# Expert stage of a routed feed-forward: the activated rows are transposed by two transposing transfers per tile instead of by TensorE

## The chip, the cores and the metric

The kernel runs on one core of one Trainium2 chip. The metric is the device time of one execution in microseconds (us). The profiler's trace is of one such execution.

## What is computed

16 signals of 4000 samples are cut into 250 tokens each, embedded, passed through one attention layer, and then through a transformer layer whose feed-forward part is routed: each of the 4000 token rows goes to its 2 best of 8 experts. The change is in that last part alone:

```
g = einsum('td,edf->etf', flat, Wg)      # 256 -> 512, eight experts
u = einsum('td,edf->etf', flat, Wu)
a = silu(g) * u
o = einsum('etf,efd->etd', a, Wd)        # 512 -> 256
moe_out = einsum('te,etd->td', w, o)     # w: the weights of the 2 chosen experts
```

Every product is made with float16 halves: a value is split into a high part (its float16) and a low part (what is left, as float16), and high x high, high x low and low x high are added up in PSUM.

## The kernel before

Everything is written out by hand: each engine has its own program, and semaphores are the only order between engines. The first stages (embedding, attention, routing) run to about 640 us. There the routed rows are written to `x_rows` in DRAM, sorted by expert. The expert stage, which follows, runs over 70 tiles of 128 rows; the steps of tiles 0 to 5 are partly woven into the end of the stage ahead of it. For tile i of expert e:

- SyncE's queue loads the rows (`load_rows`, `m_load`, L492) and their weights and scales (L494).
- TensorE transposes the rows (`m_transpose_x`, L857), VectorE splits them (`m_copy_x`, L1708 and L1710) into `xTh` and `xTl`.
- TensorE multiplies by the gate and the up weights (`m_up`, L869, six matmuls of 512 columns each for `G` and for `U`).
- ScalarE makes silu of G (`m_silu`, L1183), VectorE multiplies it by U (`m_gate`, L1716) into the float32 rows `ga`, of which there are two buffers.
- TensorE transposes `ga` in four pieces into two PSUM banks (`m_transpose_a`, L877). ScalarE copies each bank as float16 into `gaTh` (its `m_copy_a`, L1188) and VectorE subtracts that from the bank into `gaTl` (its `m_copy_a`, L1723).
- TensorE multiplies by the down weights (`m_down`, L885, twelve matmuls of 256 columns), ScalarE scales the result by the routing weight (`m_out`, L1199), and GpSimd adds it to the rows of `h2_rows` in DRAM by an indirect transfer (`m_scatter`, L2017), behind a small instruction that takes its waits (`take_wait`, L1887).

TensorE's order for one tile step is: down of tile i-1, G of tile i+1, transposes of `ga` of tile i, transposes of x of tile i+2, U of tile i+1, down of tile i. ScalarE's order is: copies of tile i, silu of tile i+1, out of tile i. VectorE's order is: subtractions of tile i, copies of x of tile i+2, gate of tile i+1. All queues run strictly in order. After the last tile, the sums are read back, clipped, added and written out (L555, L1875, L1876, L1286).

Of the kernel before, what the change touches and what calls it, by code (L numbers as in the profile page):

```python
# [29 lines left out]
D, MID = 256, 1024  # L30
# [3 lines left out]
NE, F, TOPK = 8, 512, 2  # L34
FC = F // 128
# [65 lines left out]
def build(nc, x, tWh, tbh, tWo, tbo, tWr, tbr, aWq, abq, aWk, abk, aWv, abv, ln1, ln2, fWq, fWk, fWv, fWo,  # L101
# [9 lines left out]
    with ctx:  # L111
# [164 lines left out]
        EARLY_BUFFERS, LATE_BUFFERS = Carve(FREE_B), Carve(FREE_Z)  # L276
# [3 lines left out]
        gs = EARLY_BUFFERS((F,))  # L280
        ga = [LATE_BUFFERS((F,)) for _ in range(2)]
        gaTh, gaTl = LATE_BUFFERS((FC, 128), f16), LATE_BUFFERS((FC, 128), f16)
# [44 lines left out]
        m_dve m_counts m_maps m_zero m_fill m_x0 m_x1 m_xT_ps0 m_xT_ps1 m_xT_high m_xT m_g_ps m_u_ps m_silu m_a m_aT_ps m_aT_high  # L327
        m_aT m_y_ps m_y m_meta0 m_meta1 m_meta2 m_meta3 m_gate m_sc0 m_sc1
        f_dve f_out f_st f_h0 f_h1 f_h2 f_h3 f_h4 f_h5 f_h6 f_h7"""
# [229 lines left out]
        def _(pe):  # L559
# [292 lines left out]
            G, U, XT, AT, Y = 1, 2, 5, (7, 6), 4  # L852
# [21 lines left out]
            def m_transpose_a(i, par):  # L874
                pe.wait_ge(s["m_a"], i + 1)
                for c in range(FC):
                    last = tr(bank(AT[c // 2], (2, 128))[:, c % 2], ga[par][:, 128 * c:128 * (c + 1)], ident)  # L877
                last.then_inc(s["m_aT_ps"], 1)

            def m_down(i, e):  # L880
                pe.wait_ge(s["m_aT"], i + 1)
                pe.wait_ge(s["m_y"], i + 1)
                for c in range(FC):
                    for n, (ap, wp) in enumerate(((gaTh, WDH), (gaTh, WDL), (gaTl, WDH))):
                        last = mm(bank(Y, (D,)), ap[:, c], flat(wp[:, ds(e, 1), c, :]),  # L885
                                  start=(c == 0 and n == 0), stop=(c == FC - 1 and n == 2))
                last.then_inc(s["m_y_ps"], 1)
# [4 lines left out]
            def m_first_half(i, par, use, e):  # L892

                m_up(i, par, e, 0)
                if later(i):
                    m_transpose_a(i - 1, 1 - par)
# [24 lines left out]
            def m_early_a(c, i):  # L921
                if final(c):
                    m_transpose_a(i, i % 2)

            def step(m1, k0, k1, k2, k3):
# [22 lines left out]
                m_early_a(m1, 0)  # L948
# [44 lines left out]
            def m_four_steps(j, last=False, known=None):  # L993
# [3 lines left out]
                for k in range(1, 5):  # L997
                    m_down(4 * j + (k - 1), e[k - 1])
# [12 lines left out]
            m_down(TILES - 2, expert(TILES - 2))  # L1011
            m_transpose_a(TILES - 1, 1)
            m_down(TILES - 1, expert(TILES - 1))
# [3 lines left out]
        def _(act):  # L1017
# [167 lines left out]
            def m_copy_a(i):  # L1185
# [870 lines left out]
```

## Time and profile before

| | |
|---|---|
| median of 3 runs | 1010.64 us (1010.56 to 1012.95) |
| profiled execution, its own time | 1006.78 us |
| its span in the trace | 1005.0 us |
| TensorE busy | 904.3 us, 90% of the span |
| VectorE busy | 695.5 us, 69% |
| ScalarE busy | 528.0 us, 53% |
| GpSimd busy | 332.4 us, 33% |

The trace shows start and length of every instruction and what ended the idle time ahead of it. An engine's busy share over the whole span mixes stages; for this change only the stretch from about 640 to 975 us matters. Starts of back-to-back matmuls lie closer together than their lengths, since they are pipelined; the chain of work that ended last gives the time that each group really takes.

### The profile page before, as it was taken

Reading aid. Unit: us, or ns where it says so; the run is one execution under the profiler, and the core shown is the slowest. Engines: PE = TensorE matmul, PEld = TensorE weight load, DVE = VectorE, ACT = ScalarE, POOL = GpSimd, SP = SyncE. Lnnn points to the kernel's source line nnn. Section 1 sums busy time; section 2 is a strip of 40 time slices with the busy share of each in tenths; the row PEclk is TensorE's granted clock in tenths of the full one; section 3 lists DMA queues with packets and bytes.
Section 4 is the critical chain, followed back from the end, with each engine's and each line's share of the span. In section 5 each row is a group of like instructions: output and inputs, shape, how many; then the busy total and the mean of one; then the engine's idle time right before and its main releaser. Section 6 shows DMA issues by size and latency. Waiting matters only on the chain.

```text
span 1005.0 us, 22354 instructions
## 1 busy us (share of the span) xinstructions
PE 904.3 (90%) x6397; PEld 590.7 (59%) x6398; DVE 695.5 (69%) x1928; ACT 528.0 (53%) x1153; POOL 332.4 (33%) x519
## 2 busy tenths in 40 slices
PE   7999965799999999999999978789999999999950
PEld 2787843556666666666656644456666666666630
DVE  6789734789999999999989877645444444545426
ACT  3877713367767666666676755533333333333320
POOL 1000002225444445554444342443333434333330
PEclk7999977799999999999999989999999999999985
DMA  6322100001001111110100224243333343333339
GB/s 162 112 84 78 50 1 0 2 2 34 27 25 29 29 32 32 32 29 25 27 27 26 72 73 127 77 93 60 58 56 62 54 64 54 60 57 60 58 47 312
DMA packets 67928, 58.00 MB, mean 58 GB/s; under 512 B 25245, under 2 KB 59583, under 8 KB 67888
## 3 DMA queue, kind: packets, MB, share of 16 engines
q1 hardware_dynamic: 43016, 33.47, 12.6%
q0 software_dynamic: 18416, 17.96, 11.0%
q10 hardware_dynamic: 6456, 6.06, 1.8%
q8 instruction: 22, 0.36, 0.1%
q14 instruction: 18, 0.15, 0.0%
HBM read 29.70 MB, written 27.18 MB: 57 GB/s over the span
## 4 chain that ended last, share of the span: by engine, by line
PE 76%; DVE 8%; DMA 5%; ACT 4%; issue 3%; SPq 1%; POOL 1%; POOLq 0%; DVEq 0%; ACTq 0%
PE bank L869 16%; PE bank L885 8%; PE bank L608 7%; PE bank L648 4%; PE bank L756 4%; PE bank L721 3%; PE bank L794 3%; PE bank L752 3%; PE bank L778 3%; PE bank L877 3%; PE bank L781 3%; PE bank L819 3%; PE bank L674 2%; DMA h_rows<-pool 2%; PE bank L803 2%
## 5 line engine op out<-in xcount | busy, mean ns | idle before, releaser
L869 PE MATMUL bank<-WH,pool 128*128 x560 | 190.7, 381 | 2.9 <-DVE pool L1710 2.9
L1723 DVE TENSOR_TENSOR pool<-bank,pool 128x256 f16<-128x256 f32 x140 | 52.9, 419 | 163.2 <-ACT pool L1188 153.7
L1584 DVE TENSOR_REDUCE pool<-bank 125x4 f32<-125x500 f32 x192 | 125.1, 673 | 12.8 <-PE bank L756 6.5
L2017 POOL DMA_INDIRECT h_rows<-pool x70 | 108.8, 1554 | 23.6 <-issue 22.5
L1139 ACT ACTIVATE pool<-bank 125x500 f32<-125x500 f32 x192 | 106.6, 614 | 8.5 <-PE bank L781 8.2
L885 PE MATMUL bank<-pool 128*128 x840 | 104.9, 274 | 4.0 <-DVE pool L1723 3.1
L869 PE MATMUL bank<-WL,pool 128*128 x280 | 106.7, 381 | 0.0
L1199 ACT ACTIVATE pool<-bank,pool 128x256 f32<-128x256 f32 x70 | 33.3, 475 | 128.4 <-PE bank L885 128.4
L885 PEld LDWEIGHTS bank<-pool 128*128 128x128 f16 x840 | 75.8, 97 | 37.6 <-issue 25.2
L1892 POOL TENSOR_TENSOR pool<-pool,mhalf 125x2 f32<-125x2 f32 x32 | 27.7, 864 | 209.7 <-DVE pool L1467 209.7
L1887 POOL TENSOR_TENSOR gate_p<-mhalf 1x1 f32<-1x1 f32 x134 | 27.3, 204 | 195.7 <-DMA h_rows<-pool 131.6
L608 PE MATMUL bank<-pool 128*128 128x256 f16 x768 | 90.9, 275 | 0.6 <-DVE pool L1409 0.5
L1188 ACT ACTIVATE pool<-bank 128x256 f16<-128x256 f32 x140 | 46.1, 381 | 80.5 <-PE bank L877 80.5
L869 PEld LDWEIGHTS bank<-WH,pool 128*128 128x128 f16 x560 | 55.0, 98 | 54.6 <-issue 2.9
L1970 POOL DMA_INDIRECT x_rows<-pool x64 | 79.0, 1234 | 20.0 <-issue 20.0
L608 PEld LDWEIGHTS bank<-pool 128*128 128x128 f16 x768 | 75.3, 99 | 14.4 <-DVE pool L1409 1.1
L756 PE MATMUL bank<-pool 128*128 128x250 f16 x384 | 74.5, 275 | 3.6 <-ACT pool L1130 2.0
L781 PE MATMUL bank<-pool 128*128 128x500 f16 x192 | 71.7, 387 | 1.4 <-ACT pool L1139 1.3
L1076 ACT ACTIVATE pool<-bank,bqk 128x250 f16<-128x250 f32 x64 | 26.5, 466 | 68.8 <-PE bank L648 68.8
L756 PEld LDWEIGHTS bank<-pool 128*128 128x128 f16 x384 | 36.6, 99 | 39.9 <-ACT pool L1130 15.7
L1409 DVE TENSOR_TENSOR pool<-pool 128x500 f16<-128x500 f32 x64 | 42.2, 675 | 18.2 <-ACT pool L1040 17.9
L778 PE MATMUL bank<-maskkb,identb 125*128 125x500 bf16 x128 | 49.6, 388 | 5.7 <-DMA pool<-pool 3.2
(277 smaller groups left out, 2006.4 us busy)
## 6 DMA issues: line engine op xcount, KB each, us to landing
pool<-x_rows SPq DMA_DIRECT2D x70, 128.0 KB, 2.2
pool<-in_L_ffn_Wg SPq DMA_DIRECT2D x16, 256.0 KB, 2.7
pool<-in_L_ffn_Wu SPq DMA_DIRECT2D x16, 256.0 KB, 3.0
pool<-in_L_ffn_Wd SPq DMA_DIRECT2D x8, 512.0 KB, 5.2
h_rows<-pool SPq DMA_DIRECT2D x16, 250.0 KB
pool<-h_rows SPq DMA_DIRECT2D x8, 448.0 KB
out<-pool ACTq DMA_DIRECT2D x8, 448.0 KB
x_rows<-pool SPq DMA_DIRECT2D x9, 134.0 KB, 3.1
```

What stands on the lines that cost most here:

```text
L608: mm(o, hp[par][:, at:at + FULL], wp[:, m, :], start=(m == 0 and n == 0), stop=False)
L756: last = mm(o[:, j], QTs[:, (2 * two + j) * QT + t], KTs[:, g * QT + k:(g + 2) * QT:QT, 0:T], start=(t != k), stop=True, skip_group_check= ...
L778: mm(o, identb[0:T, :], maskkb[0:T, :].unsqueeze(1).to_broadcast([T, REP, T]), start=True, stop=False)
L781: mm(o, KTs[:, ORDER.index(g) * QT + k], QTs[:, pair * QT + t:(pair + REP) * QT:QT, 0:T], start=(t != k), stop=True).then_inc(s["b_st_ps"], 1)
L869: last = mm(bank((G, U)[which], (F,)), xp[:, c], flat(wp[:, ds(e, 1), c, F * which:F * (which + 1)]), start=(c == 0 and n == 0), stop=(c = ...
L885: last = mm(bank(Y, (D,)), ap[:, c], flat(wp[:, ds(e, 1), c, :]), start=(c == 0 and n == 0), stop=(c == FC - 1 and n == 2))
L1139: A(PT[n // NKV % 2][0:T, n % NKV], bank(RING[n % 2], (REP * T,), parts=T), ACT.Exp, scale=float(HD) ** -0.5).then_inc(s["b_exp"], 1)
L1188: A(gaTh[:, 2 * n:2 * n + 2], bank((7, 6)[n], (2, 128)), ACT.Copy).then_inc(s["m_aT_high"], 1)
L1584: V.tensor_reduce(heads_, bank(RING[n % 2], (2, 2, T), parts=T), AX.X, ALU.max).then_inc(s["b_s_max"], 1)
L1723: last = V.tensor_tensor(gaTl[:, half], bank((7, 6)[n], (2, 128)), gaTh[:, half], ALU.subtract)
L1970: P.indirect_dma_start(out=x_rows, out_offset=bass.IndirectOffsetOnAxis(ap=dnow[0:T, k, t:t + 1], axis=0), in_=h2[0:T, t], in_offset=None) ...
L2017: P.indirect_dma_start(out=h2_rows, out_offset=bass.IndirectOffsetOnAxis(ap=meta_of(i, k).bitcast(i32)[:, NE:NE + 1], axis=0), in_=yo[par] ...
```

## The change

`m_transpose_a` is gone from TensorE, and with it the two PSUM banks that it wrote. ScalarE now casts `ga` itself, all 512 columns in SBUF, into a new float16 buffer `gah` (`m_high`), and VectorE subtracts it from `ga` into `gal` (`m_low`). ScalarE's queue then issues one transposing transfer from `gah` to `gaTh` and one from `gal` to `gaTl`, 128x512 float16 each, from SBUF to SBUF. Each is preceded by a copy of one element that takes its waits (`take_wait`). `gaTh` and `gaTl` have two buffers now, `gah` and `gal` one each. `m_down` waits for the first transfer, does its eight matmuls with the high part, waits for the second, and does the four with the low part.

```diff
-            def m_transpose_a(i, par):
-                pe.wait_ge(s["m_a"], i + 1)
-                for c in range(FC):
-                    last = tr(bank(AT[c // 2], (2, 128))[:, c % 2], ga[par][:, 128 * c:128 * (c + 1)], ident)
-                last.then_inc(s["m_aT_ps"], 1)
-
-            def m_down(i, e):
-                pe.wait_ge(s["m_aT"], i + 1)
+            def m_down(i, par, e):
+                pe.wait_ge(s["m_aTh"], i * 16 + 16)
                 pe.wait_ge(s["m_y"], i + 1)
                 for c in range(FC):
-                    for n, (ap, wp) in enumerate(((gaTh, WDH), (gaTh, WDL), (gaTl, WDH))):
-                        last = mm(bank(Y, (D,)), ap[:, c], flat(wp[:, ds(e, 1), c, :]),
-                                  start=(c == 0 and n == 0), stop=(c == FC - 1 and n == 2))
+                    for n, wp in enumerate((WDH, WDL)):
+                        mm(bank(Y, (D,)), gaTh[par][:, c], flat(wp[:, ds(e, 1), c, :]), start=(c == 0 and n == 0), stop=False)
+                pe.wait_ge(s["m_aTl"], i * 16 + 16)
+                for c in range(FC):
+                    last = mm(bank(Y, (D,)), gaTl[par][:, c], flat(WDH[:, ds(e, 1), c, :]), start=False, stop=(c == FC - 1))
                 last.then_inc(s["m_y_ps"], 1)
...
-            def m_copy_a(i):
-                act.wait_ge(s["m_aT_ps"], i + 1)
-                for n in range(2):
-                    A(gaTh[:, 2 * n:2 * n + 2], bank((7, 6)[n], (2, 128)), ACT.Copy).then_inc(s["m_aT_high"], 1)
+            def take_wait(word):
+                A(gate_v[:, word:word + 1], asc[0:1, 0:1], ACT.Copy)
+
+            def m_high(i, par):
+                act.wait_ge(s["m_a"], i + 1)
+                if later(i):
+                    act.wait_ge(s["m_aTh"], i * 16)
+                A(gah, ga[par], ACT.Copy).then_inc(s["m_gah"], 1)
+                act.wait_ge(s["m_gah"], i + 1)
+                if later(i, 1):
+                    act.wait_ge(s["m_y_ps"], i - 1)
+                take_wait(0)
+                act.dma_start_transpose(gaTh[par], gah).then_inc(s["m_aTh"], 16)
+
+            def m_low(i, par):
+                act.wait_ge(s["m_gal"], i + 1)
+                take_wait(1)
+                act.dma_start_transpose(gaTl[par], gal).then_inc(s["m_aTl"], 16)
...
-            def m_copy_a(i):
-                for n in range(2):
-                    dve.wait_ge(s["m_aT_high"], i * 2 + (n + 1))
-                    half = slice(2 * n, 2 * n + 2)
-                    last = V.tensor_tensor(gaTl[:, half], bank((7, 6)[n], (2, 128)), gaTh[:, half], ALU.subtract)
-                last.then_inc(s["m_aT"], 1)
+            def m_low(i, par):
+                dve.wait_ge(s["m_gah"], i + 1)
+                if later(i):
+                    dve.wait_ge(s["m_aTl"], i * 16)
+                V.tensor_tensor(gal, ga[par], gah, ALU.subtract).then_inc(s["m_gal"], 1)
```

ScalarE's queue near the end of the expert stage, the rows of one tile and the row ahead of them (a row is a line, an operation, what it writes and reads, its shape, and the semaphores that it waits for). Before:

```order
L1199 ACTIVATE pool<-bank,pool 128x256
...
L1188 ACTIVATE pool<-bank 128x256 [waits m_aT_ps]
L1188 ACTIVATE pool<-bank 128x256
L1183 ACTIVATE pool<-bank,pool 128x512 [waits m_a,m_g_ps,m_meta1]
L1194 TENSOR_LOAD tiles
L1194 ISA x2
L1199 ISA [waits m_sc0,m_meta0,m_y_ps]
L1199 ACTIVATE pool<-bank,pool 128x256
```

The same place now:

```order
L1202 ACTIVATE pool<-bank,pool 128x256
...
L1181 ACTIVATE pool<-pool 128x512 [waits m_aTh,m_a]
L1175 ACTIVATE gate_v<-asc 1x1 [waits m_y_ps,m_gah]
L1186 DMA_TRANSPOSE pool<-pool 128x4x128
L1175 ACTIVATE gate_v<-asc 1x1 [waits m_gal]
L1191 DMA_TRANSPOSE pool<-pool 128x4x128
L1172 ACTIVATE pool<-bank,pool 128x512 [waits m_a,m_g_ps,m_meta1]
L1197 TENSOR_LOAD tiles
L1197 ISA x2
L1202 ISA [waits m_sc0,m_meta0,m_y_ps]
L1202 ACTIVATE pool<-bank,pool 128x256
```

Between the out of one tile (L1199, now L1202) and the silu of the tile after the next (L1183, now L1172) there stood two copies out of PSUM; there now stand one cast, two copies of one element and two transfers.

TensorE's queue at the same stage, from U of one tile to the down matmuls. Before, with the transposes of `ga` ahead of U:

```order
L877 MATMUL bank<-C,pool 128x128 [waits m_a]
L877 MATMUL bank<-C,pool 128x128 x3
L869 ISA [waits m_a]
L869 MATMUL bank<-WH,pool 128x512
...
L885 ISA [waits m_y,m_aT]
L885 MATMUL bank<-pool 128x256
```

Now:

```order
L870 ISA [waits m_a]
L870 MATMUL bank<-WH,pool 128x512
...
L880 ISA [waits m_y,m_aTh]
L880 MATMUL bank<-pool 128x256
...
L883 MATMUL bank<-pool 128x256 [waits m_aTl]
L883 MATMUL bank<-pool 128x256 x3
```

The four transposes (L877) are gone. The one wait for both halves in front of the down matmuls became two, the second in front of the last four.

## Rows read from the trace of the kernel before

**Rows 1.** The page's first part: busy time, share of the span, instructions.

```profile
PE 904.3 (90%) x6397; PEld 590.7 (59%) x6398; DVE 695.5 (69%) x1928; ACT 528.0 (53%) x1153; POOL 332.4 (33%) x519
```

**Rows 2.** Stretches: length; busy time of PE, PEld, DVE, ACT, POOL; clock; DMA.

```profile
700.00:750.00 50.00, 49.86 (x329) 32.04 (x327) 23.86 (x55) 18.37 (x43) 19.10 (x22) 1.00 0.38 58
645.00:650.00 5.00, 2.95 (x23) 1.93 (x24) 4.55 (x23) 1.81 (x3) 1.89 (x3) 1.00 0.23 70
180.00:190.00 10.00, 8.01 (x45) 5.86 (x44) 7.11 (x18) 4.29 (x8) 2.56 (x8) 0.56 0.01 2
```

**Rows 3.** The chain that ended last, one tile step: start us, us, what.

```profile
703.75 1.29 PE bank L869 x6
705.04 0.44 PE bank L877 x4
705.48 0.22 PE bank L857 x2
705.70 1.29 PE bank L869 x6
706.99 1.33 PE bank L885 x12
```

**Rows 4.** Groups of instructions, 650 to 950 us: busy, mean ns, idle before.

```profile
L1723 DVE TENSOR_TENSOR pool<-bank,pool 128x256 f16<-128x256 f32 x128 | 48.4, 419 | 152.0 <-ACT pool L1188 142.5 <-issue 9.5
L1716 DVE SCALAR_TENSOR_TENSOR pool<-bank,pool 128x512 f32<-128x512 f32 x64 | 47.5, 742 | 0.5 <-PE bank L869 0.5
L1183 ACT ACTIVATE pool<-bank,pool 128x512 f32<-128x512 f32 x64 | 44.3, 693 | 0.0
```

**Rows 5.** The timeline of one tile's down and out, 762 to 764 us.

```profile
762.16 1.50 PE L885 MATMUL bank<-pool 128*128 x12
...
763.50 0.38 PE L869 MATMUL bank<-WH,pool 128*128 x1
...
763.88 0.47 ACT L1199 ACTIVATE pool<-bank,pool 128x256 f32<-128x256 f32 x1 [1.79 <-PE bank L885]
```

**Rows 6.** Groups by form, whole span: SBUF operands on ScalarE and VectorE.

```profile
L1156 ACT ACTIVATE pool<-pool 125x256 f32<-125x256 f32 x32 | 13.0, 413 | 3.2 <-DVE pool L1656 3.2
L1176 ACT ACTIVATE pool<-pool 128x1024 f16<-128x1024 f32 x8 | 8.3, 1056 | 9.8 <-DMA pool<-in_L_ffn_Wd 9.8
L1212 ACT ACTIVATE pool<-asc 128x2 f32<-128x2 f32 x1 | 0.2, 203 | 0.0
L1573 DVE TENSOR_TENSOR pool<-pool 125x512 f16<-125x512 f32 x16 | 10.9, 684 | 0.0
```

**Rows 7.** DMA issues: queue, count, KB each, median us from issue to landing.

```profile
pool<-x_rows SPq DMA_DIRECT2D x70, 128.0 KB, 2.2
...
pool<-x_rows SPq DMA_DIRECT2D x70, 6.0 KB, 1.7
h_rows<-pool POOLq DMA_INDIRECT x70, 3.9
...
pool<-H ACTq DMA_DIRECT2D x3, 40.0 KB, 2.8
```

**Rows 8.** How long issuing one transfer holds its queue: ns, minimum, median, maximum.

```profile
L492 SPq DMA_DIRECT2D pool<-x_rows x64: 337/338/362, 662.8 to 955.2; - x64
...
L1286 ACTq DMA_DIRECT2D out<-pool x16: 324/922/1881, 983.7 to 1001.3; - x16
...
L2017 POOL DMA_INDIRECT h_rows<-pool x70: 1552/1553/1647, 654.0 to 973.3; - x70
```

**Rows 9.** The chain that ended last, at the last tiles.

```profile
964.03 3.74 DMA h_rows<-pool
...
968.65 3.79 DMA h_rows<-pool
972.67 0.18 POOL gate_p L1887
```

**Rows 10.** The timeline, the last two downs and the last out.

```profile
965.24 1.50 PE L885 MATMUL bank<-pool 128*128 x12
...
968.56 1.57 PE L885 MATMUL bank<-pool 128*128 x12 [1.38 <-DVE pool L1723]
...
970.27 0.48 ACT L1199 ACTIVATE pool<-bank,pool 128x256 f32<-128x256 f32 x1 [2.37 <-PE bank L885]
```

More of the change, by code:

```diff
@@ L280, in build @@
         gs = EARLY_BUFFERS((F,))
+        gaTh, gaTl = ([LATE_BUFFERS((FC, 128), f16) for _ in range(2)] for _ in range(2))
         ga = [LATE_BUFFERS((F,)) for _ in range(2)]
-        gaTh, gaTl = LATE_BUFFERS((FC, 128), f16), LATE_BUFFERS((FC, 128), f16)
+        gah, gal = LATE_BUFFERS((F,), f16), LATE_BUFFERS((F,), f16)
         yo = [LATE_BUFFERS((D,)) for _ in range(2)]
@@ L326, in build @@
         b_lg_ps b_lmx b_lexp b_both b_cnt_ps b_dest b_scat b_h2_free
-        m_dve m_counts m_maps m_zero m_fill m_x0 m_x1 m_xT_ps0 m_xT_ps1 m_xT_high m_xT m_g_ps m_u_ps m_silu m_a m_aT_ps m_aT_high
-        m_aT m_y_ps m_y m_meta0 m_meta1 m_meta2 m_meta3 m_gate m_sc0 m_sc1
-        f_dve f_out f_st f_h0 f_h1 f_h2 f_h3 f_h4 f_h5 f_h6 f_h7"""
+        m_dve m_counts m_maps m_zero m_fill m_x0 m_x1 m_xT_ps0 m_xT_ps1 m_xT_high m_xT m_g_ps m_u_ps m_silu m_a m_aTl m_gah
+        m_aTh m_y_ps m_y m_meta0 m_meta1 m_meta2 m_meta3 m_gate m_sc0 m_sc1
+        m_gal f_out f_st f_h0 f_h1 f_h2 f_h3 f_h4 f_h5 f_h6 f_h7"""
         s = {n: sem(n) for n in names.split()}
@@ L894, in m_first_half @@
                 m_up(i, par, e, 0)
-                if later(i):
-                    m_transpose_a(i - 1, 1 - par)
                 if use is not None:
@@ L947, in step @@
                 c_output(m1, 0)
-                m_early_a(m1, 0)
                 m_early_up(m1, 1, 0, 0)
@@ L1010, in _ @@
             m_four_steps((TILES - 2) // 4 - 1, last=True)
-            m_down(TILES - 2, expert(TILES - 2))
-            m_transpose_a(TILES - 1, 1)
-            m_down(TILES - 1, expert(TILES - 1))
+            m_down(TILES - 2, 0, expert(TILES - 2))
+            m_down(TILES - 1, 1, expert(TILES - 1))
         @block.scalar
@@ L1204, in m_early_silu, with m_early_high, m_early_low @@
                     m_silu(i, i, 0)
-            def m_early_a(c, i):
+            def m_early_high(c, i):
                 if final(c):
-                    m_copy_a(i)
+                    m_high(i, i)
+            def m_early_low(c, i):
+                if final(c):
+                    m_low(i, i)
             def m_table(c):
@@ L1225, in step @@
                 a_bias(k3, 1)
-                m_early_a(k0, 0)
+                m_early_high(k0, 0)
                 c_squares(k0)
@@ L1231, in step @@
                 c_copy_h2(k0)
+                m_early_low(k0, 0)
                 m_early_silu(k0, 1)
@@ L1266, in m_four_steps @@
                     if not (isinstance(i, int) and i == 0):
-                        m_copy_a(i)
+                        m_high(i, k % 2)
+                        m_low(i, k % 2)
                         m_silu(i + 1, (k + 1) % 4, j + (k + 1) // 4)
@@ L1275, in _ @@
                 m_four_steps(j)
-            m_copy_a(TILES - 2)
+            m_high(TILES - 2, 0)
+            m_low(TILES - 2, 0)
             m_silu(TILES - 1, 1, TILES // 4)
             m_out(TILES - 2, 0, TILES // 4)
-            m_copy_a(TILES - 1)
+            m_high(TILES - 1, 1)
+            m_low(TILES - 1, 1)
             m_out(TILES - 1, 1, TILES // 4)
@@ L1748, in m_early_a @@
                 if final(c):
-                    m_copy_a(i)
+                    m_low(i, i)
                     V.memset(zer[:, 0:ID], 0.0)
@@ L1855, in m_four_steps @@
                         continue
-                    m_copy_a(i - 1)
+                    m_low(i - 1, (k - 1) % 2)
                     m_copy_x((k + 1) % 2, 2 * j + (k + 1) // 2 + 1, i + 1)
@@ L1865, in _ @@
                 m_four_steps(j)
-            m_copy_a(TILES - 2)
+            m_low(TILES - 2, 0)
             m_gate(TILES - 1, 1, TILES // 4)
-            m_copy_a(TILES - 1)
+            m_low(TILES - 1, 1)
             for i in range(NPAIR):
-                ch = Chain(dve, s["f_dve"], i, 1)
+                ch = Chain(dve, s["m_dve"], 24 + i, 1)
                 h = flat(hsum[i][0:T])
```

9 lines of the change are left out of this document (3 added, 6 removed).

## Prediction

> **What bounds the kernel now.** I read the busy shares first: TensorE works 90% of the span, no other engine more than 69% [rows 1]. A share over the whole span says nothing of one stage, so I read the stretches next: from 700 to 750 us TensorE is busy 49.86 of 50 us at full clock, the other engines less than half [rows 2]. The chain of work that ended last gives the true length of a tile step there: 1.29 (G) + 0.44 (transposes of `ga`) + 0.22 (transposes of x) + 1.29 (U) + 1.33 (down) = 4.57 us, all TensorE [rows 3]. The groups of the stage say the same from the other side: VectorE's subtraction stood idle 152 us waiting for ScalarE [rows 4], which cost nothing. So a step is bound by the sum of TensorE's groups, and everything else has slack inside it.
>
> **What is removed.** Four transposes per tile, 0.44 us of the 4.57 [rows 3]. If nothing else came to bind, a step would be 4.13 us. ScalarE loses two copies out of PSUM and VectorE two subtractions of 256 columns (419 ns each [rows 4]); neither engine was on the path.
>
> **What is added, as a chain.** The old order was loose, since TensorE itself made the transposes between G and U. The new one passes through three other parties, and its start is fixed by ScalarE's order: the cast of tile i stands behind the out of tile i-1, which waits for the down of tile i-1. Let 0 be the moment at which TensorE goes from down of tile i-1 to G of tile i+1 (763.50 in [rows 5]).
>
> - Out of tile i-1 starts at 0.38 and takes 0.47 [rows 5]: ends at 0.85.
> - The cast, 128x512 from SBUF to SBUF. No such row exists. On ScalarE 256 columns from SBUF take 413 ns and 1024 take 1056 [rows 6], so by the line between them 0.63: ends at 1.48.
> - The copy of one element, 0.20 (the nearest is the 128x2 row [rows 6]), and a few hundredths for its semaphore: the first transfer is issued at 1.75.
> - VectorE's subtraction, 0.68 by the 125x512 row on SBUF operands [rows 6], ends at about 2.2, so it is hidden if issuing the first transfer holds ScalarE's queue for over 0.25 us.
> - **The hold** of the queue by a transposing transfer: the trace has none. Plain loads of 128 rows hold SyncE's queue 0.34, the stores of 112 partitions by 4 pieces on ScalarE's own queue 0.92, the indirect transfer GpSimd's 1.55 [rows 8]. The source here is 128 partitions by 4 blocks, which is most like the stores: I take 1.0, with 0.34 and 1.55 as ends. With another 0.20 for the second element copy, the second transfer is issued at 2.95.
> - **The landing** of such a transfer after its issue: 1.7 for 6 KB and 2.2 for the same 128 KB as a plain load, 2.8 for 40 KB from SBUF to SBUF on ScalarE's own queue, 3.9 for the indirect one [rows 7]. I take 2.6, between the row of the same size and the row of the same path, with 1.7 and 3.9 as ends.
> - The high half has landed at 4.35, the low half at 5.55. From an event to the start of its waiter I take 0.2 (down ends at 763.66, out starts at 763.88 [rows 5]). TensorE has done G, x and U by 2.80 and then waits 1.75 us; the eight high matmuls (8/12 of 1.33, 0.89) run from 4.55 to 5.44; after another pause the four low ones (0.44) run from 5.75 to 6.19.
>
> That is the next zero, so a step becomes 6.2 us in place of 4.57, 1.6 more, though TensorE has less to do. The loop closes only through out, cast, transfer and down. ScalarE's remaining order fits inside: behind the second hold (3.95) silu of tile i+1 ends at 4.64 (0.693 [rows 4]), the gate at about 5.5 (0.742 [rows 4]), before the next cast needs it at 7.05. VectorE's copies of x now wait behind the new subtraction until 2.2, and are needed only at 6.2.
>
> A rule of the Trainium skill bears on the landing. "Advanced Engine Details and Errata", section "X-Bar Transpose (TRN2)", says that such transfers are as fast as regular ones. By it the landing would be the 2.2 of the plain load, the step 5.8, and the time about 1096; no row of before shows a transposing transfer, so the trace is silent on it.
>
> **The sum.** Some 67 steps at 1.63 us: +109. At the end, before, the last down starts 3.32 after the one ahead of it, and the last out is done by 970.75 while its scatter is taken only at 972.67, behind the scatter ahead of it [rows 9, 10]; now the last step costs a whole loop, some 2.9 more than 3.32, and the lag of 1.9 behind the scatters goes, since they get 6.2 us each and need some 4.6 (964.03 to 968.65 [rows 9]): +1. In the woven tiles 0 to 5 two holds of 1.0 lie ahead of ScalarE's other work: +2. Together +112 us on the profiled execution's 1006.8, 1119; its time lies 3.9 below the median of the runs, so I give 1122 for the median. A measurement of this kernel can tell about 0.3% (3 us) from no change.
>
> **The ends of the unknown costs.** With hold 0.34 and landing 1.7, the second transfer is issued at 2.4 (VectorE's subtraction decides now), the high half is used from 3.65 to 4.54 and the step ends at 4.98: +27 us, 1038. So even the cheapest rows make it slower. With 1.55 and 3.9 the second is issued at 3.5 and lands at 7.4, the step is 8.04: +232, 1245. With what I hold likely (hold 0.6 to 1.3, landing 2.2 to 3.2) the step is 5.4 to 7.1, 1068 to 1182.
>
> **The rivals.**
> - **The transfers are hidden anyway, and it gets faster.** For it: TensorE is what bounds the stage [rows 3], and 0.44 us of its work goes. The step is 4.13 only if the low half lands by 3.5, that is 1.1 us after its earliest issue at 2.4; it equals the old 4.57 if it lands within 1.5. The quickest landing in any row is 1.7 [rows 7]. At 4.13 it would be 67 x 0.44 = 29 less, 981; and the scatters, 4.6 apart where they follow each other [rows 9], would probably hold it near the old time. Chance 0.02, half of it within 0.3%.
> - **Cheap transfers**: close to the lower end above, 1030 to 1068. Chance 0.06.
> - **The transposing itself is slow**, and the second transfer queues behind the first on the DMA engines. If one takes as long as the indirect one (3.9) and all beyond the 1.7 of the smallest transfer is engine work, 2.2, the low half lands no earlier than 1.75 + 3.9 + 2.2 = 7.85, the step is 8.5, and the time 1010 + 263 = 1274. Against it: the engines are busy only 0.38 in this stage [rows 2]. Chance 0.09. The Trainium skill, in "VectorE: DVE Perf Modes", section "The three transpose paths", speaks for this one. It gives 1309 ns for a 128x128 block by DMA against 390 ns on TensorE, and advises TensorE. Four blocks one after another would be an estimated 5.2 us a transfer and a step of some 12.9; the four transposes on TensorE cost 0.44 in this trace, far below the page's figure, so I don't take its other one for the price either.
> - **TensorE's clock falls.** It will wait a third of each step. At the lower level the groups double: G, x and U 5.6, down 2.66, a step of 8.3 in which the transfers are hidden, +247 us if all tiles run so (1258), about 1190 if half do. For it: a stretch at 0.56 of the clock with TensorE busy 8.01 of 10 us [rows 2]. Against it: 645 to 650 us, busy 2.95 of 5 and clock still 1.00 [rows 2]; my step has 4.13 of 6.2 busy and its longest pause is 1.75 us. Chance 0.10.
>
> **How the numbers follow.** The forecast's own case (1068 to 1182) has 0.73. The range reaches from 1060 to 1210: it leaves out the hidden and most of the cheap case, the slow transposing and the fully slow clock, together about 0.2. Faster by over 0.3%: 0.01; within 0.3%: 0.01; slower: 0.98.
>
> **What would show it.** In the chain of work that ended last the expert stage should no longer be TensorE alone: out, cast, the transfer and down should alternate. TensorE should wait for transfers before the first and the ninth down matmul, 1.75 and 0.3 us. The transfers should hold ScalarE's queue about 1.0 and land after 2.6. The clock should stay at 1.00, the scatters should wait for ScalarE alone, and everything up to 630 us should be unchanged. I am wrong if TensorE waits for silu or the gate (then the hold is far longer than 1.55), if the second transfer lands much later after its issue than the first, or if the clock column falls.

## The result

The changed kernel takes 1151.03 us (median of 4 runs, 1150.14 to 1154.63) against 1010.6 for the kernel before (4 runs, 1007.79 to 1012.95): 1.1398 times as long, 95% interval 1.1360 to 1.1436. The forecast was 1122, range 1060 to 1210. The profiled execution has a span of 1149.0 us, against 1005.0.

The page of the changed kernel, its parts on busy time and on the chain that ended last:

```profile
PE 928.3 (81%) x6117; PEld 570.6 (50%) x6118; DVE 697.7 (61%) x1858; ACT 555.1 (48%) x1223; POOL 339.4 (30%) x519
...
PE 48%; DMA 23%; ACT 8%; DVE 8%; issue 6%; ACTq 5%; SPq 1%; POOL 0%; POOLq 0%; DVEq 0%
```

TensorE ran 280 matmuls fewer than in [rows 1], the 280 transposes, and its share fell from 90% to 81%. Its busy time rose all the same, by 24 us (the mean length of a gate or up matmul went from 381 to 401 ns): a matmul's length counts for more when it is not pipelined behind another or runs at the lower clock, so busy time is no measure of the work. In the chain 23% is now DMA. One tile step of that chain, start and length in us, to be held against [rows 3]:

```profile
762.77 0.06 ACT pool L1202
...
763.14 0.63 ACT pool L1181
763.80 0.20 ACT gate_v L1175
764.00 1.01 ACTq L1186
...
765.08 3.53 DMA pool<-pool
...
768.65 0.62 PE bank L883 x4
```

Out (L1202), cast (L1181), the first transfer's hold of ScalarE's queue (0.20 and 1.01), the second transfer until it has landed (3.53), the last four down matmuls. Of TensorE's work only those four are left in the chain of this step. The same step in the timeline, and a later one, only the transfers, the scatters and the down matmuls:

```profile
762.39 0.38 PE L870 MATMUL bank<-WH,pool 128*128 x1
...
763.80 1.21 ACTq L1186 DMA_TRANSPOSE pool<-pool  x1
...
764.23 1.78 POOL L2027 DMA_INDIRECT h_rows<-pool  x1 [0.47 <-issue]
765.08 1.26 ACTq L1191 DMA_TRANSPOSE pool<-pool  x1
766.26 1.19 PE L880 MATMUL bank<-pool 128*128 x8 [0.90 <-DMA pool<-pool]
768.65 0.61 PE L883 MATMUL bank<-pool 128*128 x4 [1.20 <-DMA pool<-pool]
769.10 0.38 PE L870 MATMUL bank<-WH,pool 128*128 x1
...
783.19 1.56 POOL L2027 DMA_INDIRECT h_rows<-pool  x1 [0.16 <-issue]
783.53 1.21 ACTq L1186 DMA_TRANSPOSE pool<-pool  x1
...
787.25 1.58 PE L880 MATMUL bank<-pool 128*128 x8 [2.29 <-DMA pool<-pool]
```

The step from 762.39 to 769.10 is 6.71 us. TensorE waits 0.90 for the first transfer and 1.20 for the second. Where the scatter (L2027) is issued between the two transfers, it is the second that lands late (765.08 to 768.65); where it is issued 0.34 ahead of the first, that one does too (783.53 to 787.25, against 2.46 in the step of 763.80). Over the 52 steps from 700 to 1050 us this is regular. In 26 the scatter is issued 0.4 behind the first transfer, and from issue to use the first takes 2.46 and the second 3.54 on average; in 13 it is issued 0.1 ahead, and they take 2.53 and 3.09; in 13 it is issued 0.2 to 0.4 ahead, and the first takes 3.74, so that the low matmuls follow the high ones without a wait.

How long issuing a transfer holds the queue (ns, minimum, median, maximum) and how long it takes to land, first and second transfer, 680 to 1080 us:

```profile
L1186 ACTq DMA_TRANSPOSE pool<-pool x60: 1205/1208/1222, 684.8 to 1079.0; - x60
...
DMA to landing us min/median/max: 2.3/2.3/3.8
```

```profile
L1191 ACTq DMA_TRANSPOSE pool<-pool x60: 1261/1271/1353, 679.9 to 1073.5; - x60
...
DMA to landing us min/median/max: 2.5/3.1/3.6
```

The stretches, with the columns of [rows 2] (length; busy time of PE, PEld, DVE, ACT, POOL; clock; DMA):

```profile
700.00:750.00 50.00, 35.74 (x198) 19.71 (x198) 16.16 (x29) 15.94 (x38) 12.87 (x14) 0.97 0.44 78
700.00:1050.00 350.00, 256.39 (x1359) 138.39 (x1358) 115.49 (x209) 110.21 (x261) 96.50 (x104) 0.94 0.44 79
784.00:788.00 4.00, 1.71 (x11) 0.82 (x10) 1.73 (x4) 0.89 (x2) 0.75 (x1) 0.96 0.63 109
788.00:792.00 4.00, 4.00 (x17) 2.20 (x16) 0.69 (x1) 1.19 (x3) 0.83 (x2) 0.61 0.15 34
```

Every engine is now idle for a good part of the stage. The granted clock, 1.00 before, falls to the lower level (1.2 in place of 2.4 GHz) in 12 short stretches between 700 and 1050 us: here for most of 788 to 792, after four microseconds in which TensorE was busy 1.71.

**Where the 144 us of the two spans are.** The first and the last out (L1199, now L1202) bound the stage. The first is 5.3 later (647.2, now 652.5); the step behind it is 12.6 in place of 8.4, 4.1 more; the 68 steps after that take 451.4 in place of 314.6, which is 6.64 a step against 4.63 and 136.8 more; from the last out to the end there are 32.5 us in place of 34.7, 2.2 less. The sum is 144.0.

```profile
L1202 ACT ACTIVATE pool<-bank,pool x70: 473/473/475, 652.5 to 1116.5; 128x256 f32<-128x256 f32 x70
```

### The profile page after: what moved, and what is told of

Read it like the earlier page. It is cut to its first block, busy times and chain, and to the rows that moved or that the text cites. A ratio compares the mean times of both kernels' runs of the same rounds, so it can differ in the third digit from the quotient of the medians.

```text
span 1149.0 us, 22079 instructions
## 1 busy us (share of the span) xinstructions
PE 928.3 (81%) x6117; PEld 570.6 (50%) x6118; DVE 697.7 (61%) x1858; ACT 555.1 (48%) x1223; POOL 339.4 (30%) x519
## 4 chain that ended last, share of the span: by engine, by line
PE 48%; DMA 23%; ACT 8%; DVE 8%; issue 6%; ACTq 5%; SPq 1%; POOL 0%; POOLq 0%; DVEq 0%
DMA pool<-pool 19%; PE bank L609 6%; ACTq L1186 4%; PE bank L883 4%; PE bank L649 4%; PE bank L757 4%; ACT pool L1181 4%; PE bank L722 3%; PE bank L795 3%; PE bank L753 3%; PE bank L779 3%; PE bank L782 2%; PE bank L820 2%; PE bank L880 2%; PE bank L675 2%
## 5 line engine op out<-in xcount | busy, mean ns | idle before, releaser
L870 PE MATMUL bank<-WH,pool 128*128 x560 | 201.2, 401 | 1.1 <-DVE pool L1721 1.1
L1734 DVE TENSOR_TENSOR pool<-pool 128x512 f16<-128x512 f32 x70 | 48.5, 692 | 166.2 <-ACT pool L1181 166.2
L880 PE MATMUL bank<-pool 128*128 x560 | 87.5, 294 | 75.4 <-DMA pool<-pool 75.3
L1595 DVE TENSOR_REDUCE pool<-bank 125x4 f32<-125x500 f32 x192 | 125.1, 674 | 12.6 <-PE bank L757 6.5
L1727 DVE SCALAR_TENSOR_TENSOR pool<-bank,pool 128x512 f32<-128x512 f32 x70 | 52.5, 751 | 129.6 <-ACT pool L1172 129.5
L2027 POOL DMA_INDIRECT h_rows<-pool x70 | 115.8, 1654 | 21.1 <-issue 20.6
L880 PEld LDWEIGHTS bank<-pool 128*128 128x128 f16 x560 | 55.2, 99 | 124.7 <-issue 104.4
L870 PE MATMUL bank<-WL,pool 128*128 x280 | 112.3, 401 | 0.0
L1202 ACT ACTIVATE pool<-bank,pool 128x256 f32<-128x256 f32 x70 | 33.1, 473 | 152.5 <-PE bank L883 152.5
L883 PE MATMUL bank<-pool 128*128 x280 | 49.2, 305 | 53.9 <-DMA pool<-pool 53.7
L1172 ACT ACTIVATE pool<-bank,pool 128x512 f32<-128x512 f32 x70 | 48.1, 687 | 91.1 <-issue 91.1
L870 PEld LDWEIGHTS bank<-WH,pool 128*128 128x128 f16 x560 | 58.0, 104 | 59.9 <-issue 14.1
L1980 POOL DMA_INDIRECT x_rows<-pool x64 | 78.9, 1233 | 20.1 <-issue 20.1
L609 PEld LDWEIGHTS bank<-pool 128*128 128x128 f16 x768 | 75.2, 99 | 14.5 <-DVE pool L1420 1.3
L1175 ACT ACTIVATE gate_v<-asc 1x1 f32<-1x1 f32 x140 | 28.3, 202 | 79.0 <-DVE pool L1734 75.5
L883 PEld LDWEIGHTS bank<-pool 128*128 128x128 f16 x280 | 25.4, 107 | 68.9 <-DMA pool<-pool 64.8
```

What stands on the lines that cost most here:

```text
L609: mm(o, hp[par][:, at:at + FULL], wp[:, m, :], start=(m == 0 and n == 0), stop=False)
L870: last = mm(bank((G, U)[which], (F,)), xp[:, c], flat(wp[:, ds(e, 1), c, F * which:F * (which + 1)]), start=(c == 0 and n == 0), stop=(c = ...
L880: mm(bank(Y, (D,)), gaTh[par][:, c], flat(wp[:, ds(e, 1), c, :]), start=(c == 0 and n == 0), stop=False)
L883: last = mm(bank(Y, (D,)), gaTl[par][:, c], flat(WDH[:, ds(e, 1), c, :]), start=False, stop=(c == FC - 1))
L1595: V.tensor_reduce(heads_, bank(RING[n % 2], (2, 2, T), parts=T), AX.X, ALU.max).then_inc(s["b_s_max"], 1)
L1727: V.scalar_tensor_tensor(ga[k % 2], bank(2, (F,)), meta_of(i, k)[:, RA - D:RA - D + 1], gs, ALU.mult, ALU.mult).then_inc(s["m_a"], 1)
```

## The experiments

Two accounts of the surplus over the forecast. **A:** the chain out, cast, hold, hold, landing is what binds, and the second transfer lands late because the scatter of the tile before is under way. **B:** the second transfer lands late because it queues behind the first, or because transposing itself is slow. Steps below are means from the first to the last out: 69 steps, so 4.68 before and 6.72 in the changed kernel. Each kernel is the changed one with the edit shown, of which only the telling lines are printed; intervals stand where a kernel was timed in several rounds. Where none stands (2, 3, 4, 6, 7, 11 and 12) the time is that of one run; the runs of one kernel lie within about 0.5% of each other here.

**1. Cast ahead of out.** ScalarE's order becomes cast and transfers of tile i, out of tile i-1, silu of tile i+1; only the start of the chain is moved.

```diff
+                        m_out(i - 1, (k - 1) % 4, j - (k == 0), e)
                         ... (silu of the next tile)
-                        m_out(i, k, j, e)
```

> Cast, both transfers of tile i, then the out of tile i-1, then silu: the loop through out and down is cut, nothing else moves. My theory: the step of 6.6 us is a chain of latencies behind the out. With the cast behind the gate instead, a tile takes from the end of its U: 0.95 (gate) + 1.94 (to the second issue) + 2.5 to 3.1 (landing) + 0.5, over two steps with 2.8 us of TensorE between, so 4.4 to 4.9 a step; but ScalarE's own queue (two holds of 1.2 and 1.3, cast 0.65, out, silu, register load) adds up to about 4.9, which then binds: 67 x 1.7 less, about 1040 us. Rival (the transfers are slow by themselves, the DMA engines bind): the step stays near 6.5, 1140 to 1150 us. Rival (the hold alone binds ScalarE): same as mine in time, but then ScalarE's queue would already be full in the changed kernel, which it isn't.

Measured: 1118.06 us (1115.57 to 1119.02), 1.1071 times the kernel before [1.1043, 1.1098]; step 6.16. Faster by 33 us than the changed kernel, where 110 were expected. Its timeline:

```profile
801.84 0.47 ACT L1202 ACTIVATE pool<-bank,pool 128x256 f32<-128x256 f32 x1 [2.09 <-issue]
...
802.46 1.19 PE L880 MATMUL bank<-pool 128*128 x8 [1.79 <-ACT pool L1202]
...
802.93 0.75 DVE L1727 SCALAR_TENSOR_TENSOR pool<-bank,pool 128x512 f32<-128x512 f32 x1 [2.63 <-ACT pool L1172]
...
803.80 0.63 ACT L1181 ACTIVATE pool<-pool 128x512 f16<-128x512 f32 x1 [0.90 <-DVE pool L1727]
```

The late thing is now ScalarE itself. Out stands behind both holds and a register load, and starts 1.0 after the second hold has ended (issued at 799.56, held 1.27; out at 801.84), the down matmuls wait for out to free their PSUM bank, and the next cast waits with ScalarE idle for the gate, which waits for silu. The loop closes in ScalarE's queue and that wait: 803.80 to the next cast at 809.91 is 6.1.

**2. The high transfer alone.** The low one is left out, and the last four matmuls read the high half.

```diff
-                pe.wait_ge(s["m_aTl"], i * 16 + 16)
...
-                act.dma_start_transpose(gaTl[par], gal).then_inc(s["m_aTl"], 16)
```

> The second transfer is left out; the four low matmuls read the high half, so the low part of the activations is not in the result. VectorE still subtracts. My theory: the first transfer is issued 1.4 us after G starts, lands 2.3 later, then twelve matmuls: a step of 5.2 us, 95 us less than the changed kernel, about 1055. Rival (the first transfer and the rest of the chain carry the loss, the second is hidden): 1140 or more.

Measured: 1097.25 us, step 5.99. The second transfer is worth 54 us, not the 95 expected, and one transfer by itself still lands late where the scatter was issued just ahead of it (scatter at 803.62, transfer at 803.75, its first matmul at 807.06). There is no second transfer here, so that delay is not one of queueing behind another transfer. By itself it does not single out the scatter either, since a load of rows is issued at 804.15, beside the transfer; experiment 3 does.

**3. The scatter cut to 16 rows.**

```diff
-...bitcast(i32)[:, NE:NE + 1], axis=0), in_=yo[par], ...
+...bitcast(i32)[0:16, NE:NE + 1], axis=0), in_=yo[par][0:16], ...
```

> Each scatter adds only the first 16 of its 128 rows, so most rows are left out of the sum. If the second transfer lands late because it shares the DMA engines with the scatter that GpSimd issues half a microsecond after it is free (theory A), its landing falls from a median of 3.1 to about 2.5 and the step from 6.6 to about 6.0: 1105 to 1115 us. If it lands late because it queues behind the first transfer (theory B), landing and time stay: 1145 to 1151 us.

Measured: 1098.10 us, step 6.00. The second transfer:

```profile
L1191 ACTq DMA_TRANSPOSE pool<-pool x65: 1259/1262/1352, 683.8 to 1060.1; - x65
...
DMA to landing us min/median/max: 2.4/2.5/2.8
```

It still follows 1.27 behind the first, and now lands in 2.5 in place of 3.1, never over 2.8. From its issue to the first of the low matmuls it is 2.74 on average from 700 to 1050 us; in the changed kernel it was 3.48. A holds, B's queueing falls. 53 us of the 140 belong to the scatter's rows.

What the two share is seen in the DMA column of the stretches (the mean busy share of the core's 16 DMA engines; where it comes out a little above 1 it is read as full). The changed kernel: the first transfer of a tile by itself, then the second transfer beside the scatter, then both transfers beside the scatter issued ahead of them:

```profile
764.80:765.80 1.00, 0.56 (x3) 0.07 (x1) 0.54 (x2) 0.20 (x1) 1.00 (x1) 1.00 0.58 131
766.30:767.80 1.50, 1.15 (x8) 0.72 (x8) 0.51 (x1) 0.69 (x1) 0.00 (x0) 1.00 1.10 167
785.03:787.03 2.00, 0.00 (x0) 0.00 (x0) 0.00 (x0) 0.69 (x1) 0.00 (x0) 1.00 1.01 153
```

One transfer keeps the engines 0.58 busy for a microsecond. With the scatter beside it they are full for 1.5 to 2 us, and with the scatter of 16 rows they are 0.87 busy in the same place (803.11 to 804.11). Other steps show the same shares (1.07 to 1.12 in eight steps, 0.82 to 0.87 in five). So transfer and scatter together ask for more than the engines give at that moment.

**4. One transfer of 128x1024 for both halves.**

```diff
-                act.dma_start_transpose(gaTh[par], gah).then_inc(s["m_aTh"], 16)
...
-                act.dma_start_transpose(gaTl[par], gal).then_inc(s["m_aTl"], 16)
+                act.dma_start_transpose(gaT[par], gahl).then_inc(s["m_aTl"], 16)
```

> High and low halves lie side by side and go in one transfer of 128x1024, issued when VectorE has subtracted (1.6 us after the cast starts, 0.35 before the second one now). If a transfer costs mostly a fixed latency, it lands after 2.5 to 3.0 and the twelve matmuls run together: step 6.5 to 6.9, about the same time as the changed kernel, 1140 to 1165, with 1.3 us less of hold per tile. If the cost goes with the size, it lands after 4.6 or more and the step is over 8: above 1240 us.

Measured: 1242.20 us, step 7.99; clock 0.908 over the span, 0.935 in the changed kernel.

```profile
L1190 ACTq DMA_TRANSPOSE pool<-pool x50: 1247/1251/1338, 683.6 to 1075.0; - x50
...
DMA to landing us min/median/max: 3.3/3.7/4.2
```

The hold is that of a transfer of half the size, so a hold is paid by the transfer and not by the byte. Over the whole span the quickest landing was 2.8, 0.5 above the 2.3 of half the size. The time is that of the expectation's slower case, but its reason (a landing of 4.6 or more, the cost going with the size) is not what came: the landing of 3.7 lies between the two cases. High and low matmuls both wait for it, in place of 2.3 for the high ones, and the transfer starts behind the subtraction (cast 801.54, issue 803.17). TensorE waits 172.6 us for it in 680 to 1180. The lower clock has a part in it too, which isn't separated.

**5. Three spare matmuls ahead of each tile's down wait,** 512 columns each, to keep TensorE's pauses short.

```diff
+WARM_DOWN = 3
...
+                if WARM_DOWN and not (isinstance(i, int) and i < 6):
+                    keep_warm(WARM_DOWN)
```

> Three spare matmuls of 512 columns (0.65 us) stand in front of every down's first wait from tile 6 on, where TensorE waits 0.9 us or more for the first transfer. The changed kernel's clock falls to half 14 times in the stage for 3.4 us each; its steps are 6.57 in the median and 6.72 in the mean. My theory: the dips come from TensorE's waits and cost the difference between mean and median step, some 10 us: about 1140 us with a clock of 1.00 in the stage. Rival (the dips cost nothing, since the transfers bind): 1150, same as the changed kernel. Rival (the spare matmuls delay the down): up to 1190.

Measured: 1145.17 us (1145.03 to 1148.06), 1.1345 [1.1318, 1.1372].

```profile
700.00:1050.00 350.00, 276.52 (x1537) 147.95 (x1536) 116.72 (x212) 111.89 (x265) 98.30 (x106) 1.00 0.45 80
```

The clock is back at 1.00 and some 6 us are gained, net of what the spare matmuls may cost. That is 0.5%, and the two intervals overlap, so the size is uncertain; the falls of the clock are a small part of the loss at most.

**6. Out behind silu.** ScalarE: cast and transfers of tile i, silu of tile i+1, out of tile i-1 (the lines of experiment 1 in another order).

```diff
                         ... (silu of the next tile)
-                        m_out(i, k, j, e)
+                        m_out(i - 1, (k - 1) % 4, j - (k == 0), e)
```

> As e1_cast_first, with silu of tile i+1 ahead of the out of tile i-1 on ScalarE's queue. In e1 ScalarE's own loop bound: cast 0.66, holds 1.27 and 1.27, register load 1.0, out 0.37, silu 0.7, then 0.85 idle until the gate is done, 6.1 in all. Now the register load and the out lie beside the gate: 5.3 a step, about 1065 us. Rival (the DMA engines or the landing bind at about 6, not ScalarE's queue): 1110 to 1120 as e1.

Measured: 1077.53 us, step 5.53.

```profile
801.30 0.63 ACT L1181 ACTIVATE pool<-pool 128x512 f16<-128x512 f32 x1 [1.46 <-DVE pool L1727]
...
801.97 1.28 ACTq L1186 DMA_TRANSPOSE pool<-pool  x1
...
803.32 1.26 ACTq L1191 DMA_TRANSPOSE pool<-pool  x1
...
804.84 0.69 ACT L1172 ACTIVATE pool<-bank,pool 128x512 f32<-128x512 f32 x1 [1.34 <-issue]
...
805.70 0.47 ACT L1202 ACTIVATE pool<-bank,pool 128x256 f32<-128x256 f32 x1 [0.17 <-issue]
806.43 1.20 PE L880 MATMUL bank<-pool 128*128 x8 [1.68 <-ACT pool L1202]
806.48 0.63 ACT L1181 ACTIVATE pool<-pool 128x512 f16<-128x512 f32 x1 [0.30 <-DVE pool L1727]
```

Against 5.3 and about 1065 expected. Silu comes first, so the register load runs beside silu and the out beside the gate. ScalarE's turn is 5.18 (801.30 to 806.48): cast, two holds, silu, out, and at its end 0.30 of waiting for the gate. Its own work is 4.9; the gate, which hangs on TensorE's U, adds the rest. The mean of all steps lies 0.35 higher; experiment 12 tells why.

**7. The transfers of tiles from 8 on issued by SyncE's queue,** ScalarE's order as in the changed kernel.

```diff
+            def m_turn_rows(i, par):
+                sp.wait_ge(s["m_gah"], i + 1)
...
+                sp.dma_start_transpose(gaTh[par], gah).then_inc(s["m_aTh"], 16)
+                sp.wait_ge(s["m_gal"], i + 1)
...
+                sp.dma_start_transpose(gaTl[par], gal).then_inc(s["m_aTl"], 16)
```

The loads of rows stand in another order there: x of tile i+3 ahead of the transfers of tile i, the weights of tile i+2 behind them.

> The transfers of tiles 8 on are issued from SyncE's queue; ScalarE's order is that of the changed kernel, without the holds. My theory: the loss is the serial latency from out to landing, so a free ScalarE queue changes little: the second transfer still stands behind the hold of the first. 1135 to 1155 us. Rival (the hold of ScalarE's queue is the loss): a step falls by up to 2.5 us, below 1050.

Measured: 1158.94 us, step 6.86, a little slower than the changed kernel (0.7%). ScalarE no longer pays the holds, and nothing is gained: as long as the cast stands behind out, the latency of the chain is the step, not ScalarE's time.

**8. Experiments 7 and 1 together.**

> Both changes together: the cast of tile i ahead of the out of tile i-1, and the transfers from SyncE's queue from tile 8 on. Neither ScalarE's queue (cast, load, out, silu, gate: 3.6) nor the loop through out and down binds then. What is left is the latency from the end of U to the second landing, over two steps: 4.4 to 4.9 a step by the landings of 2.5 to 3.5 seen, and the scatters, 4.6 apart when serial. About 1020 us (1005 to 1040), near the kernel before. Rival (transfers and scatters share the DMA engines so badly that they bind): over 1070.

Measured: 1074.18 us (1073.57 to 1077.42), 1.0641 [1.0613, 1.0670]; step 5.57. A miss.

```profile
802.70 0.69 DVE L1762 TENSOR_TENSOR pool<-pool 128x512 f16<-128x512 f32 x1 [1.89 <-DMA pool<-pool]
...
803.62 1.22 SPq L504 DMA_TRANSPOSE pool<-pool  x1
```

Two new waits: VectorE's subtraction waits for the landing of the low transfer of the tile before, since `gal` has one buffer; and the cast is done at 801.55, while SyncE's queue is busy with loads and register loads until 803.6.

**9. Two buffers each for `gah` and `gal`, one register load per tile.**

```diff
-        gah, gal = LATE_BUFFERS((F,), f16), LATE_BUFFERS((F,), f16)
+        gahs, gals = ([LATE_BUFFERS((F,), f16) for _ in range(2)] for _ in range(2))
```

> e8 came out at 5.5 us a step, not 4.7: its trace shows VectorE's subtraction waiting for the landing of the low transfer of the tile ahead (one staging buffer), and the first transfer standing about 2 us in SyncE's queue behind two register loads of some 1 us each. Here gah and gal have two buffers and SyncE loads a tile's row number once. If these two are what held e8, the step is 4.6 to 4.9 and the time 1015 to 1035 us. Rival (the transfers and the scatters share the DMA engines so badly that landings bind): 1060 or more, as e8.

Measured: 1074.74 us (1073.44 to 1075.38), 1.0641 [1.0623, 1.0658]; step 5.53. A miss again: the buffer's wait and three of eight register loads in four tiles are gone, and the time is the same, so they bound nothing. SyncE's queue in it:

```profile
821.15 1.22 SPq L507 DMA_TRANSPOSE pool<-pool  x1
822.56 1.20 SPq L512 DMA_TRANSPOSE pool<-pool  x1
...
826.15 1.22 SPq L507 DMA_TRANSPOSE pool<-pool  x1
...
832.21 1.23 SPq L507 DMA_TRANSPOSE pool<-pool  x1
```

One turn of 5.0 goes back to back, the next takes 6.1. The chain of work that ended last has SyncE's register loads in both:

```profile
824.52 0.34 SPq L490
...
829.79 0.29 SPq L490
...
830.48 0.39 SPq L490
```

The short turn has one, the long one two, behind the head of the loop over four tiles (L565, from 829.43): `m_row` is called once more there. So this long turn is the queue's own too. Three turns of other lengths stand between two such heads: two of 5.0, and one that goes from 5.1 to 7.1.

**10. The scatter held back** until the second transfer of the next tile has landed.

```diff
+                if not (known and i in (0, TILES - 1)):
+                    po.wait_ge(s["m_aTl"], 16 * i + 32)
```

> The changed kernel, in which only the scatter of tile i-1 also waits until the second transfer of tile i has landed, so that its packets no longer lie beside either transfer. The result is complete. If the collision with the scatter is what makes the second transfer (3.5 us from issue to its first matmul) and every third first transfer (3.7 instead of 2.5) late, the step falls from 6.6 to about 5.9, as with the 16-row scatter (1098): 1100 to 1110 us. Rival (in e3 it was GpSimd's shorter work or the fewer bytes to DRAM, not the placing): 1145 to 1155.

Measured: 1136.76 us (1135.41 to 1138.30), 1.1258 [1.1237, 1.1279]. In the right direction, about a third of the size expected.

```profile
804.74 1.55 POOL L2029 DMA_INDIRECT h_rows<-pool  x1 [0.46 <-issue]
...
805.87 1.22 ACTq L1186 DMA_TRANSPOSE pool<-pool  x1
...
809.62 1.32 PE L880 MATMUL bank<-pool 128*128 x8 [2.32 <-DMA pool<-pool]
```

The second transfer now lands in 2.7 (median), but the scatter meets the first of the following tile, whose median goes from 2.3 to 2.9. The collision was moved. In 28 of the 55 steps from 700 to 1050 us the scatter is issued 0.9 to 1.5 ahead of a first transfer, which then takes 3.72 from issue to use on average; in 26 it is issued over 2 us ahead, and the first takes 2.58. It costs whichever transfer falls on it.

**11 and 12. The small scatter of experiment 3 in 9 and in 6.**

> The version with the transfers from SyncE's queue and two staging buffers each, whose step from the first to the last out was 5.53 us on average and which took 1074.7, with the scatter cut to 16 of its 128 rows (112 rows of each tile are not added: part of the result is left out). Its SyncE queue shows steps of 5.0 us between first transfers at which it goes back to back (821.15 to 826.15) and others of 6.1 (826.15 to 832.21). Theory A: the 5.0 steps are the queue's own length, the longer ones come from transfers that land late beside the scatter. Then nearly all steps fall to 5.0 to 5.1 and the time is 1010 + 69 x (5.05 - 4.68) + about 10 for the later start, 1040 to 1050. Theory B: the longer steps come from the order of the queues themselves (SyncE behind its loads, ScalarE's cast behind the gate), whatever the scatter does: 1070 to 1078, as before.

Measured: 1053.07 us, step 5.24. The turns of SyncE's queue are now 5.0, 4.8, 4.9 and 5.9, over and over (804.60, 809.56, 814.40, 819.34, 825.27). Theory A in the main, though the time lies above its 1040 to 1050: the turns that went up to 7.1 are gone, so those came of late landings, and all four are now the queue's own length. The one in four that stays long is the one with the loop's head and the second register load (822.70 to 824.13), the 6.1 that experiment 9 showed; the expectation had put it down to the scatter.

> The version with ScalarE's order high, low, silu of the next tile, out of the tile before (1077.5 us, 5.53 us a step), with the scatter cut to 16 of its 128 rows (112 rows of each tile are not added). In the changed kernel that cut gave 53 us. Theory A: in this order ScalarE's own queue is the loop (5.18 us for one turn read from the timeline: cast, two holds, silu, out, the wait for the gate), so late landings matter only for the part of the mean above it: 69 x 0.35 = 24 us at most come off, 1052 to 1066. Theory B: the landings still make the step, and the cut gives about 50 again: 1025 to 1035. No change at all, 1074 to 1081, would say that the loop is all ScalarE's and its other waits.

Measured: 1053.69 us, step 5.23, 24 us less than experiment 6. That is the 5.18 of ScalarE's turn: with the late landings gone, the queue binds, with a wait of 0.44 for the gate in each turn (24.9 us in 57 turns from 700 to 1000).

No version that computes the whole result came below 1074 us, 6% above the kernel before.

## Why the prediction held, and where it was short

The sign, the mechanism and the likeliest case were right: a step is the loop of out, cast, transfer and down, with TensorE waiting in it. The time lay 29 us above the forecast. Two of the three signs by which the prediction said that it would be wrong did appear, and both belong to terms of its sum rather than to its loop: the second transfer lands much later after its issue than the first, and the clock column falls. Point by point, with 0 at 762.39 as the prediction counts it:

- **Out** starts at 0.38, as forecast. The **cast** takes 0.63, as forecast, and starts at 0.75 (0.85), since two instructions of ScalarE overlap by 0.1.
- **The element copy** takes 0.20, but the transfer is issued beside it: first issue at 1.41 (1.75). **VectorE's subtraction**, 0.69, is hidden.
- **The hold**, 1.21 and 1.27 (1.0, with ends 0.34 and 1.55): choosing by the 112-partition stores of [rows 8] was near. The second issue is at 2.69 (2.95): by here the chain is 0.26 ahead of the forecast.
- **The landing** is the step that failed in size. With the wake-up the forecast had 2.8 for both. The first is 2.80 on average, but that agreement is luck, a mean of 2.5 undisturbed and 3.7 beside the scatter; the second is 3.57 in this step and 3.48 on average. The prediction took the landing as a property of the transfer, and looked for what else might delay it only in the DMA engines' mean share, 0.38 [rows 2]. That mean is made of stretches in which they are full and others in which they are idle: in the kernel before, the share is 0.99 from 763 to 764 us, behind the scatter issued at 760.13 and the load of rows issued at 761.39, and 0.00 from 760 to 761. It did not ask what is issued at the same moment: the scatter of the tile before, released by the same out that releases the cast, falls upon the pair in all 52 steps from 700 to 1050 us.
- **TensorE's** last four down matmuls took 0.45, as forecast; the eight took about 1.0 (0.89), which counts only in the steps in which the first transfer is late.

The step of 762.39 is thus -0.26 + 0.77 = 0.51 above the forecast's 6.19, 6.71 less rounding. Without the scatter's rows it would have been 5.90 (experiment 3, over the same 68 steps), a little below the forecast. A second error went the other way: the 4.57 of the kernel before was read from one step, and its mean is 4.63.

- **The steps.** The forecast's 109 for 67 steps and the 2.9 that it gave to the last one make 111.9; the 68 steps took 136.8 more than before.
- **The start** of the stage was put at +2, for two holds, and is 5.3 + 4.1 = 9.4. The trace shows long landings there: the second transfers of tiles 0 and 1 are issued at 644.41 and 657.06 and first used at 651.31 and 663.88, 6.8 to 6.9 us later, while the routing stage still stores rows (L527, L1980). No experiment tested this.
- **The end** behind the last out was put at -1.9 (the lag behind the scatters) and is -2.2.
- The sum: 24.9 + 7.4 - 0.3 = 32.0, from the forecast's 112 to the 144.0 of the spans.

The rivals: **hidden transfers** were out of reach, the two best chains that could be built still cost 5.2 a step with the scatter nearly gone (experiments 11 and 12). **Slow transposing**: 8 blocks of 128x128 land within 0.5 us of 4 (experiment 4), and four land in 2.3. The 1309 ns for each block that the Trainium skill gives in "VectorE: DVE Perf Modes", section "The three transpose paths", would make 5.2 of it as an estimate; the trace does not agree. The Trainium skill's "Advanced Engine Details and Errata", section "X-Bar Transpose (TRN2)", calls these transfers as fast as regular ones; the trace agrees for a transfer that nothing disturbs, 2.3 against the 2.1 of the plain load of the same size, and no longer beside the scatter. **The clock**: the forecast's own check, 1.00 throughout, failed. It is 0.94 from 700 to 1050 us, yet that is worth about 6 us of 140 (experiment 5). That part of the slower matmuls falls into time in which TensorE would have waited anyway is likely, and not shown.

The scatters waited for ScalarE alone, as forecast, and silu and the gate were never in the way in the changed order; they came to be in the first version that shortened the chain (experiment 1). Removing 0.44 us of the binding engine's work had bought a loop of 6.6 us; with ScalarE reordered, its two holds, the cast, silu, out and a short wait for the gate made 5.2, still above the 4.63 that TensorE needed before.

That the scatter delays a transfer by about 1 us was shown by its size (experiment 3) and its place (experiment 10), and that the DMA engines are full while it does by their shares. What stays open is what fills them, the number of packets or the bytes, and whether a scatter of another kind would do the same.

## What to carry to other kernels

Work taken from the busiest engine is only a gain if the path that replaces it fits into what that engine still has to do; follow it from the event that releases it (here an out at the far end of the step) to the engine's next wait, before its own cost is looked at. Price a transfer with three numbers, what it holds of its queue, what it takes to land, and what else is issued in the same microsecond, and lay the whole queue of the issuing engine end to end: it is the next bound as soon as the latency is repaired. A loop bound by latency is improved by order (74 us by moving one call in experiment 6); taking work off the engine that issues gives nothing before that (experiment 7) and 44 us after it (experiment 8 against 1). And a mean busy share of 0.38 can be an engine that is full for a third of the time: look at it in the microseconds in which the new transfer will run.

## What the runs showed of the hardware

- A transposing transfer of 128x512 float16 within SBUF holds the queue that issues it about 1.2 us, on ScalarE's queue (medians 1.21 and 1.27) as on SyncE's (1.19 and 1.22), against 0.34 for the plain load of the same size; one of 128x1024 holds it 1.25. It lands in 2.3 at the quickest, the larger in 2.8.
- Beside an indirect scatter of 128 rows it lands up to 1.5 us later (3.8 for the first and 3.6 for the second at most from 680 to 1080 us; 2.8 for the second with 16 rows). The delay depends on how far apart the two are issued: with the scatter 0.9 to 1.5 us ahead of the transfer 3.72 on average from issue to use, over 2 us ahead 2.58 (experiment 10).
- One such transfer keeps the 16 DMA engines 0.58 busy for 1 us, from about 1 us behind the start of its issue; with the scatter beside it they are full (1.07 to 1.12 over 1.5 us).
- An instruction that takes a value from memory into a register is unseen in busy time, and out's idle time is listed only as "issue". In experiment 1 it and the small instructions with it took 1.0 us of ScalarE's queue, from the end of the second hold (800.83) to out (801.84). The head of a loop with one more such load made a turn of SyncE's queue 1.0 us longer (experiment 11: 5.9 against 4.9).
- With TensorE busy 256 of 350 us and pausing up to 2.6 us, the granted clock fell to its lower level 12 times, 0.94 on average; with three more matmuls in each pause (276.5 of 350) it stayed at 1.00. The busy time alone does not tell: it was 252.3 of 350 in experiment 1 with a clock of 1.00, and 236.6 in experiment 7 with 0.98.
